# Zeroing a DRAM scratch area in 2 MB transfers, two at the start and one per attention batch

### What does this kernel compute?

```python
x = x + 0.5 * _L0_ffn_ref(_layernorm(x), ...)   # 8 experts, top 2, all computed, plus a shared one
x = x + _L0_attn_ref(_layernorm(x), ...)        # 16 heads, 2nd-order Taylor feature map, causal
x = x + 0.5 * _L0_ffn_ref(_layernorm(x), ...)
x = x + 0.5 * _L1_ffn_ref(_layernorm(x), ...)   # 160 experts, top 8, tokens routed
x = x + _L1_attn_ref(_layernorm(x), ...)        # 8 heads, softmax
x = x + 0.5 * _L1_ffn_ref(_layernorm(x), ...)
```

```python
logits = jnp.einsum('btd,ed->bte', x, gate_w)
_, idx = jax.lax.top_k(logits + lb_bias, K)
sel_logits = jnp.take_along_axis(logits, idx, axis=-1)
w = jax.nn.sigmoid(sel_logits)
w = w / (jnp.sum(w, axis=-1, keepdims=True) + 1e-06)
...
hidden = jnp.square(jax.nn.relu(jnp.einsum('nd,ehd->neh', xf, w1)))
expert_out = jnp.einsum('neh,edh->ned', hidden, w2)
moe_out = jnp.einsum('ned,ne->nd', expert_out, we).reshape(Bx, Tx, Dx)
```

### What does the change do?

The first layer's six fills of six groups (3 MB) become two fills of four groups (2 MB), and each fill in the attention covers four groups (2 MB) in place of three (1.5 MB). In all 2 x 4 + 16 x 4 = 72 groups are written where 6 x 6 + 16 x 3 = 84 were; 72 is the number that the two halves use. The tensor `slots_in` has 72 groups where it had 84. Nothing else differs.

```diff
-FILL, FIRST_FILL, FIRST_FILLS = 3, 6, 6
+FILL, FIRST_FILL, FIRST_FILLS = 4, 4, 2
 assert BATCH * FILL + FIRST_FILLS * FIRST_FILL >= HALVES * GROUPS
```

### Where does the old version spend its time?

One profiled execution on the slowest core, in us unless ns is written; L12 is line 12 of the kernel. 1 busy time (PEld: TensorE's weight loads), 2 busy tenths in 40 slices (PEclk: granted clock), 3 DMA queues, 4 the chain that ended last, 5 costly groups with the idle time before them and its releaser, 6 DMA issues.

```text
span 2394.1 us, 41934 instructions
## 1 busy us (share of the span) xinstructions
PE 1594.5 (67%) x12646; PEld 1324.8 (55%) x12646; DVE 1533.9 (64%) x4405; ACT 879.9 (37%) x1814; POOL 1155.8 (48%) x1159
## 2 busy tenths in 40 slices
PE   4785999899988774447767766763765777677000
PEld 3564888888886653346656654452544666566000
DVE  6474555555546779537767776977875766777333
ACT  3574555555535544112222115742861222211000
POOL 1342000000003347777656637756774765764676
PEclk9896888988876987679887877976987988777555
DMA  9863877787734432469998855512436999986222
GB/s 335 229 145 54 149 129 133 144 136 131 133 54 108 117 93 81 145 210 328 314 300 280 263 186 129 128 41 82 131 113 181 317 325 296 298 265 224 89 57 56
DMA packets 363816, 414.68 MB, mean 173 GB/s; under 512 B 49669, under 2 KB 298441, under 8 KB 363593
## 3 DMA queue, kind: packets, MB, share of 16 engines
q1 hardware_dynamic: 281576, 323.85, 50.7%
q0 software_dynamic: 32768, 67.17, 9.3%
q10 hardware_dynamic: 49248, 20.99, 3.4%
HBM read 237.49 MB, written 174.33 MB: 172 GB/s over the span
## 4 chain that ended last, share of the span: by engine, by line
PE 37%; DVE 20%; POOL 11%; issue 9%; SPq 9%; DMA 8%; ACT 4%; DVEq 2%; ACTq 0%; POOLq 0%
PE bank L1179 8%; POOL slots_in L1113 5%; POOL yr L1127 5%; SPq L923 4%; PE bank L977 4%; PE bank L989 3%; DVE ysum L1064 3%; DMA slots_out<-yg 3%; PE bank L1220 3%; PE bank L1001 3%; PE bank L1212 2%; SPq L1143 2%; DVE yg L1099 2%; DVE yr L1063 2%; PE bank L1187 1%
## 5 line engine op out<-in xcount | busy, mean ns | idle before, releaser
L1113 POOL DMA_INDIRECT slots_in<-xn_all,into x512 | 503.8, 984 | 280.5 <-issue 173.3
L1127 POOL DMA_INDIRECT yr<-slots_out,row x432 | 421.1, 975 | 261.6 <-issue 123.0
L977 PE MATMUL bank<-ident,xg 128*128 128x128 f32 x1152 | 199.3, 329 | 255.8 <-DVE half_T L1075 161.5
L977 PEld LDWEIGHTS bank<-ident,xg 128*128 128x128 f32 x1152 | 159.3, 169 | 279.2 <-issue 235.7
L1024 ACT ACTIVATE half_T<-bank 128x512 f32<-128x512 f32 x144 | 86.0, 597 | 573.4 <-PE bank L977 381.4
L1381 DVE SCALAR_TENSOR_TENSOR score<-score,causal 128x384 f32<-128x384 f32 x256 | 146.8, 614 | 220.1 <-ACT score L1282 220.0
L1099 DVE COPY yg<-bank 128x512 f32<-128x512 f32 x288 | 184.7, 684 | 158.5 <-PE bank L1001 107.4
L1179 PE MATMUL bank<-v,score 128*128 128x65 f32 x1536 | 224.4, 303 | 39.5 <-DVE y_tok L1399 39.2
L1371 POOL TENSOR_TENSOR qk_parts<-qk_rest,qk_parts 128x512 bf16<-128x512 f32 x32 | 40.7, 1294 | 417.3 <-ACT qk_parts L1312 417.3
L1179 PEld LDWEIGHTS bank<-v,score 128*128 128x128 f32 x1536 | 212.2, 219 | 48.3 <-DVE score L1381 35.0
L989 PE MATMUL bank<-half_T,score 128*64 128x128 f32 x2304 | 196.9, 325 | 0.0
(11 more groups left out here) (213 smaller groups left out, 3458.2 us busy)
## 6 DMA issues: line engine op xcount, KB each, us to landing
xg<-slots_in SPq DMA_DIRECT2D x144, 512.0 KB
slots_out<-yg SPq DMA_DIRECT2D x144, 512.0 KB
spread<-roots SPq DMA_DIRECT2D x32, 1024.0 KB, 8.9
slots_in<-fill SPq DMA_DIRECT2D x16, 1536.0 KB, 5.5
slots_in<-fill SPq DMA_DIRECT2D x6, 3072.0 KB, 26.3
wd<-in_moe_experts ACTq DMA_DIRECT2D x576, 32.0 KB
wd<-in_moe_experts SPq DMA_DIRECT2D x576, 32.0 KB
bounce<-qk_parts SPq DMA_DIRECT2D x32, 384.0 KB, 2.8
```

Of the source, the lines that this page charges most:

```text
L977: last = nc.tensor.transpose(bank[j // QUAD][:, (j % QUAD) * P:(j % QUAD + 1) * P], xg[:, G % 4, j * D:(j + 1) * D], ident[:])
L1113: nc.gpsimd.indirect_dma_start(slots_in, bass.IndirectOffsetOnAxis(into8[:, half, at:at + 1], 0), xn_all[:, own_tiles(r) + t, :], None).th ...
L1127: nc.gpsimd.indirect_dma_start(gathered_rows(u)[:, k, :], None, slots_out[half], bass.IndirectOffsetOnAxis(row8[:, half, at:at + 1], 0))\
```

### How long did it take before?

| what | value |
|---|---|
| median of the runs | 2394.49 us |
| the profiled execution, its own time | 2395.7 us |
| its span in the trace | 2394.1 us |
| TensorE busy, granted clock over the span | 67%, 0.804 |
| VectorE, ScalarE, GpSimd busy | 64%, 37%, 48% |
| DMA, 20 to 52 us | 396 GB/s |
| DMA, 52 to 70 us | 380 GB/s, TensorE busy 8.86 us |
| DMA, 70 to 80 us | 173 GB/s, TensorE busy 0 us |
| DMA, 237 to 690 us (first attention) | 135 GB/s, DMA engines 78% busy, TensorE busy 414.94 us |
| fills of 3072 KB | x6, 26.3 us to landing in the median, issued from 20.87 to 50.14 us |
| fills of 1536 KB | x16, 5.5 us to landing in the median, issued from 236.35 to 673.46 us |

### What did the forecast say?

The first layer's start was taken as bound by the DMA queue, where six fills delay the roots' store. 2394.5 - 13.5 (start) + 0.5 (attention) = 2381.5 us, range 2376 to 2387; faster by over 0.3% 0.92.

### Did it help?

Change in run time: -0.6%.

| | before | after |
|---|---|---|
| median | 2394.19 us (6 runs, 2392.42 to 2403.22) | 2381.22 us (6 runs, 2374.70 to 2391.39) |
| profiled execution, its own time | 2395.7 us | 2374.7 us |
| its span, granted clock | 2394.1 us, 0.804 | 2372.8 us, 0.814 |

The ratio is 0.994, with a 95% interval of 0.9914 to 0.9966. The profiled execution of after is the fastest of its six, so its span, 21.3 us shorter, shows more than the medians, 13.0 us apart.

What follows compares the result with a forecast made beforehand.

Steps and rivals of the forecast that it cites:

- the undisturbed length of the start: First layer's start: with the queue empty, ready roots to landed spread takes the later layer's 10.0 us, not 23.5; 13.5 us less.
- The 0.5 us: First layer's start: ScalarE and VectorE finish the second half's router by 65.2 us, spread lands at 64.9; at most 0.5 us lost.
- whether the fills have drained when the roots are ready: First layer's start: two fills, 4.2 MB, leave the queue empty near 34 us, long before the roots are ready at 54.92.
- 0 to 1 us: Attention: each fill grows by 0.52 MB, an estimated 1.3 us, but no engine waits for a DMA; 0 to 1 us back.
- the way to slower: Attention: all 16 larger fills push q_rows and k_rows onto the path; 21 us back, giving 2402 us; slower 0.02.
- stands behind them: First layer's start: the roots' small store, ready at 54.92 us, queues behind six fills; the chain waits 11.00 us for its landing.
- What follows should move forward as a whole: After the first layer's start: nothing else binds there, so all later work should come earlier by the start's saving.

### Why was the prediction right, and where it was incomplete?

**The main cause.** In the kernel before, six fills, 18.9 MB, kept the DMA engines busy until almost 70 us at about 400 GB/s. The first layer's roots of the gates were ready at 54.92 us, landed in DRAM only at 70.34, and were then loaded back for the first expert, which started at 78.47. With two fills, 4.2 MB, the engines are all but idle from about 33 us, the roots land at 56.4 and the first expert starts at 65.4: 13.1 us sooner. Of these, 4.4 us are SyncE's issuing of the last roots, which the full queue had held up, and 9.5 us the wait for their landing; the load after them took 0.85 us longer than before. The attention begins 13.2 us sooner, and the medians are 13.0 us apart (2394.19 and 2381.22 us; the ratio's interval, 0.9914 to 0.9966, is 8 to 21 us).

**The size, read from a twin.** The prediction took the undisturbed length of the start, from the ready roots to the landed load, from the later layer of the same kind, 10.0 us against 23.5, and added 0.5 us for the other engines. It forecast 13.0 us at the start; 13.1 were measured. A later stage of the same kernel that runs the same code without the suspected load gave the size. The 0.5 us came out for another reason than the one forecast. They were put down to ScalarE and VectorE being busy with the second half's gates until 65.2 us; in the trace of after VectorE had been idle for 4.5 us when the load landed at 65.4, and ScalarE for 0.8 us when it got its first values. It was the load that took 8.9 us, in place of the 8.4 of the later layer. With four fills of 3 MB the expert started at 64.8, so nothing held it to 65.2. That this term fitted is luck.

**The drain is a threshold.** The prediction argued that what counts is whether the fills have drained when the roots are ready. With five fills of 3 MB the first expert started at 71.19 us, with four at 64.78, with two of 2 MB at 65.4. One fill less is 3.15 MB, at 405 GB/s 7.8 us, and gave 7.3; the second less gave another 6.4, and taking 8.4 MB more from the start gave nothing more. A saving in proportion to the bytes taken off the start is ruled out by this series, and one by the program's whole traffic by a kernel that wrote 8.4 MB more in the attention and took the same time (ratio 0.9998).

**The attention's larger fills.** 0 to 1 us was forecast, because no engine's wait in that stage ends with a DMA and the rows of q and k are loaded about a batch ahead. With this part alone the kernel took between 6.2 us less and 5.0 us more than before, and its 15 batches 437.3 us against 437.1. With fills of 3 MB, three times the growth, they took 439.0. So the way to slower, 16 fills that each push the loads back by 1.3 us, 21 us in all, falls; a cost of 1 or 2 us can't be excluded. Both arguments for it were weaker than they looked. A fill was to land before the next store of the parts of q and k, 7.3 us behind it at the closest; but in the kernel before one such store is issued 6.9 us behind a fill and one 0.44 us, and in the trace of after one 5.5 us, while fills take 7.1. And the loads don't land a batch (29 us) ahead: past the first batch the rows landed 2.2 to 6.6 us before TensorE first read them, in the kernel before, and 0.8 to 6.9 us in the trace of after. A fill of 2 MB lands 1.6 us later than one of 1.5 MB (7.1 and 5.5 us after its issue), and this lead took it up. With fills of 3 MB it was used up at the second batch, where TensorE waited 1.2 us for the rows. So the conclusion is carried by a lead of a few us, not by one of a batch.

**The step that was incomplete: "stands behind them".** The prediction laid the delay to the place of the roots' store in its queue. When the store and the first load back were issued on ScalarE's queue, with all six fills left on SyncE's, the store landed at 64.1 us, 6.2 us sooner, but the load took 15.1 us in place of 8.0, and the first expert started at 79.3 us; the 8 us that this was expected to give did not come (ratio 0.9987, interval 0.9969 to 1.0005). The place in the queue explains why a store of 16 KB pieces waited for all that had been issued before it, but a better place for it did not help the start. The load that followed shared the DMA engines with the last fills, until about 72 us, and with the second and third load, which SyncE issued at the same moment. How much each cost it was not separated, and a kernel in which the store alone moves to the other queue was not run; that the bytes still to be moved would make that start late too is argued. ScalarE waited 9.7 us for the store, which held the second half's gates back, but not the first expert: VectorE had been idle for 8.9 us when the load landed. The Trainium skill, "DMA: Bandwidth & Descriptors", section "Issuing engines are not separate DMA queues", says that transfers started by different engines run on the same 16 DMA engines and interleave, and that another issuing engine saves only the time of the issue; for the start as a whole the trace of that kernel agrees, with the engines 100% busy from 64 to 79 us and the expert no sooner. For the small store alone it does not: counted from its last issue, so with the time of the issues left out, it took 4.1 us less than in the shared queue. The same page of the Trainium skill, section "Queues, rings and completion order", says that a DMA engine takes turns between queues packet by packet, while within a queue it goes in order; the store's 6.91 us on a queue of its own, against 11.00 us of waiting behind the fills and 1.50 on an idle one, fit that.

**What the trace of after shows beyond this.** Its span is 21.3 us shorter, 8.1 us more than the start gives: 5.1 in the first attention and 3.0 behind it. "What follows should move forward as a whole" holds for the medians and not for this pair of spans. The kernel with only the attention's fills changed had the same fills there and took 437.3 us, not 432.0, and the stretch after the last fill, the same in seven kernels, took 1707 to 1727 us at granted clocks of 0.804 to 0.814. The 5.1 us are TensorE's own: for some 2930 matmuls it was busy 393.7 us, in the kernel before 398.7, at granted clocks of 0.88 and 0.87; with only the attention's fills changed the clock was 0.88 too, and the stretch took 437.3 us. So this excess is of the size of the variation between executions, and it is not shown to be the change's. Which condition of the chip makes it was not tested.

### What carries over to other kernels?

Bulk writes that nobody needs for long should be drained before the first small transfer that the path waits for: compare their bytes, at the rate that the trace shows for that stretch, with the time at which that transfer becomes ready. Below that limit fewer bytes gain nothing, and a queue of its own for the small transfer gained nothing here, where bulk loads followed it on the same engines. Spread the rest over a stage in which loads land ahead of their use, read that lead batch by batch from the trace (here it was 2 to 7 us), and measure the slack by making the added transfers much larger than planned.

### What did the runs show of the hardware?

Issuing a fill costs SyncE 0.38 us on an idle queue, but with more queued the issue itself takes longer, for one fill up to 14.9 us. Two fills of 2 MB took 0.98 us to issue, four of 3 MB 5.41, five 20.45 and six 29.27:

```profile
21.11 5.41 SPq L700 DMA_DIRECT2D slots_in<-fill  x4
```

```profile
21.17 20.45 SPq L700 DMA_DIRECT2D slots_in<-fill  x5
```

The first is SyncE's timeline with four fills, the second with five: the fifth adds 15 us, so anything that SyncE is to do behind it comes late too. Here SyncE had nothing to do before 52 us. The small transfers behind the fills are held up in the same way: with six fills the four issues of the roots took 8.13 us, with two fills 2.43.
